# First pass of a two-pass transformer kernel: convolution in 32-by-32 tiles, and a new order of units, statistics and row tiles

## The diff under test

The convolution uses TensorE as sixteen tiles of 32x32. Its weights are diagonal blocks of 32x32, and one step (one tap) of 16 small matmuls serves four channel groups: tile (r, ci) multiplies rows 32r to 32r+31 of channel group 4g+ci and writes partitions 32ci to 32ci+31 of bank 4+r. The result stands in another order of channels, and the rows of Wc are put in that order on the host. There are two such groups per block, after channel groups 1 and 4. The 56 diagonal matrices of 128x128 are replaced by 56 of 32x32, made by one VectorE instruction.

TensorE and ScalarE go through the units of a block in a new order, with k and the two halves of the turned `h2` between the decay and gate products; all use bank pairs 0-1 and 2-3 in turn. The four row statistics of the next block stand behind the eight decays. The first row tile is mixed up to state 5 and the second up to k before the last states are waited for. The next block's rows are turned before the fourth row tile. Outside the blocks, the loads of x for block 1 wait for the memory weights, the casts of the expert weights move from second-pass blocks 0 to 5 to blocks 1 to 5, and three of the last weight pages are loaded earlier.

```diff
+UNITS = [("zz", 0), ("zz", 1), ("zz", 2), ("k", 0), ("zz", 3), ("zz", 4), ("h2", 0), ("zz", 5), ("h2", 1),
+         ("zz", 6), ("zz", 7)]
+MIX = [(0, 0, 16), (1, 0, 10), (0, 16, 18), (1, 10, 18), (2, 0, 18), (3, 0, 18)]
+LOC_AT = {2: (0, 0), 3: (0, 2), 5: (1, 0), 6: (1, 2)}
...
+            w.wait_ge(wmem_in, 48)
             for tt in range(TPF):
                 load_x(TPF + tt)
...
+            for i in range(2):
+                w.wait_ge(x1_out[i], 16 * NB)
+            w.wait_ge(xn_ready, NT - 2)
+            load_page(13)
             w.wait_ge(sh1_acc, 12)
             load_page(4)
+            w.wait_ge(x1_ready, NT)
+            load_page(15)
             x1_landed(w)
             w.wait_ge(xn_ready, NT)
-            w.wait_ge(x1_ready, NT)
-            for i in range(13, 16):
-                load_page(i)
+            load_page(14)
...
-                if b < 6:
-                    for i in range(3 * b, 3 * b + 3):
+                if 1 <= b <= 5:
+                    for i in range(18 * (b - 1) // 5, 18 * b // 5):
                         cast_page(i)
...
+            def convolve(F, g):
+                w.wait_ge(halo_ready, F + 1)
+                w.wait_ge(dve_setup, N_SETUP)
+                if g:
+                    w.wait_ge(loc_ready, F * DC + 4)
+                elif F > 0:
+                    w.wait_ge(mixed_ready, 2 * TPF * F)
+                for s in range(7):
+                    for ci in range(4):
+                        c = 4 * g + ci
+                        for r in range(4):
+                            rs = slice(32 * r, 32 * r + 32)
+                            i = pe.matmul(bank(4 + r)[32 * ci:32 * ci + 32, :], diags[rs, c * 7 + 6 - s],
+                                          hT[rs, c, HP - s:HP + FT - s], start=(s == 0), stop=(s == 6),
+                                          tile_position=(32 * r, 32 * ci))
+                i.then_inc(conv_acc, 1)
...
-                    for s in range(7):
-                        idx = c * 7 + (6 - s)
-                        i = pe.matmul(bank(4 + c % 2), diags[:, idx * P:(idx + 1) * P],
-                                      hT[:, c, HP - s:HP + FT - s], start=(s == 0), stop=(s == 6))
-                    i.then_inc(conv_acc, 1)
...
+                for u, (kind, c) in enumerate(UNITS):
+                    pair_emptied(F, u - 2)
+                    b0 = 2 * (u % 2)
+                    if kind == "zz":
...
+                        if c in (1, 4):
+                            convolve(F, c // 4)
...
+                for tt, k0, k1 in MIX:
+                    if tt == 3 and F + 1 < NB:
                         turn_x(F + 1)
+                    mix(F, tt, k0, k1)
...
                 for c in range(DC):
                     decay(F, c)
-                    if c % 2 == 1 and F + 1 < NB:
-                        row_stats((F + 1) * TPF + c // 2)
                 if F + 1 < NB:
-                    block_stats(F + 1)
+                    for tt in range(TPF):
+                        row_stats((F + 1) * TPF + tt)
                 for tt in range(TPF):
                     G = F * TPF + tt
                     w.wait_ge(hn_ready, G + 1)
                     own.step(v.scalar_tensor_tensor(xr[:, G % 8], xr[:, G % 8], R1c[:, G:G + 1], bcb[:],
                                                     ALU.mult, ALU.add))
-
-                own.sync()
-                for tt in range(TPF):
-                    G = F * TPF + tt
+                    if tt == 0 and F + 1 < NB:
+                        block_stats(F + 1)
+                    own.sync()
                     for hh in range(2):
                         w.wait_ge(comb_acc, 2 * G + hh + 1)
...
-                normed2(F * TPF)
-                if F + 1 < NB:
-                    take_x(F + 1)
-                for tt in range(1, TPF):
+                for tt in range(TPF):
+                    if tt == 2 and F + 1 < NB:
+                        take_x(F + 1)
                     normed2(F * TPF + tt)
...
-        "Wc": cont(inputs["L0_attn_Wc"]),
+        "Wc": cont(np.concatenate([wc[:D].reshape(2, 4, 4, 32, D).transpose(0, 2, 1, 3, 4).reshape(D, D), wc[D:]])),
```

More of the change, by code:

```diff
@@ L152, in build @@
         eye_b = keep.take("eye_b", [P, P], BF16)
+        eye_s = keep.take("eye_s", [P, 1, 32])
         ones_b = keep.take("ones_b", [1, P], BF16)
@@ L199, in build @@
         WkV = ab.take("WkV", [P, DC, DM], BF16)
-        diags = ab.take("diags", [P, DC * 7 * P], BF16)
+        diags = ab.take("diags", [P, DC * 7, 32], BF16)
+        ab.at = max(ab.at, top + 50 * KB)
         at_wc = ab.at
@@ L322, in build @@
         N_EYE = 1 + 1 + 2 + 1 + 2 + 1
-        N_SETUP = N_EYE + DC * 7 + 1
+        N_SETUP = N_EYE + 1 + 1
         wz_in = [sem(f"wz_in{i}") for i in range(2)]
@@ L337, in build @@
         h2T_acc = sem("h2T_acc"); h2T_ready = sem("h2T_ready")
-        mix_out = [sem(f"mix_out{i}") for i in range(8)]
+        mix_out = [sem(f"mix_out{i}") for i in range(4)]
         h2T_out = sem("h2T_out")
@@ L420, in load_x, with store_h2T @@
                 sp.dma_start(out=xr[:, G % 8], in_=rows(x_in, G)).then_inc(x_land[G % 8], 16)
+            def store_h2T(F):
+                w.wait_ge(h2T_ready, DC * (F + 1))
+                sp.dma_start(out=scr_h2T[F], in_=h2Tst[:]).then_inc(h2T_out, 16)
             def load_h2T(b):
@@ L426, in load_h2T @@
                 else:
-                    w.wait_ge(conv_acc, DC * NB)
+                    w.wait_ge(conv_acc, 2 * NB)
                     w.wait_ge(k_acc, 2 * NB)
@@ L461, in sync_program @@
                     w.wait_ge(mixed_ready, 2 * (G + 1))
-                    sp.dma_start(out=rows(scr_mix, G), in_=xr[:, G % 8]).then_inc(mix_out[G % 8], 16)
+                    sp.dma_start(out=rows(scr_mix, G), in_=xr[:, G % 8]).then_inc(mix_out[G % 4], 16)
                 if F + 2 < NB:
                     for G in range(F * TPF, (F + 1) * TPF):
-                        w.wait_ge(mix_out[G % 8], 16 * (G // 8 + 1))
+                        w.wait_ge(mix_out[G % 4], 16 * (G // 4 + 1))
                         w.wait_ge(h2_ready, G + 1)
                         load_x(G + 8)
-                w.wait_ge(h2T_ready, DC * (F + 1))
-                sp.dma_start(out=scr_h2T[F], in_=h2Tst[:]).then_inc(h2T_out, 16)
+                if F < NB - 1:
+                    store_h2T(F)
             def load_page(i):
@@ L490, in sync_program @@
                     load_chunk(n)
+                    if b == 0 and r == 8:
+                        store_h2T(NB - 1)
                     if b > 0 and r == 18:
@@ L513, in sync_program @@
             load_xs(3, xs[0][:])
+            for i in range(2):
+                w.wait_ge(x1_out[i], 16 * NB)
+            w.wait_ge(xn_ready, NT - 2)
+            load_page(13)
             w.wait_ge(sh1_acc, 12)
             load_page(4)
+            w.wait_ge(x1_ready, NT)
+            load_page(15)
             x1_landed(w)
             w.wait_ge(xn_ready, NT)
-            w.wait_ge(x1_ready, NT)
-            for i in range(13, 16):
-                load_page(i)
+            load_page(14)
             store_xnT(NB - 1)
+            w.wait_ge(h_acc, RANK_AT)
             w.wait_ge(logit_acc, NB)
@@ L626, in halo @@
                 if F:
-                    w.wait_ge(conv_acc, DC * F)
+                    w.wait_ge(conv_acc, 2 * F)
                 if F % NF:
@@ L720, in gpsimd_program @@
                         w.wait_ge(h2_ready, NT)
-                        for i in range(8):
-                            w.wait_ge(mix_out[i], 16 * TPF)
+                        for i in range(4):
+                            w.wait_ge(mix_out[i], 16 * NB)
                     pool.dma_start(out=zb[:, tt], in_=rows(scr_mix, G)).then_inc(mix_in[tt], 16)
@@ L790, in turn_x, with turn_h2 @@
                     b0 = (2, 3, 0, 1)[p]
[L791 to L794, removed]
+                    if F >= 1:
+                        w.wait_ge(sig_ready, 2 * DC * F)
+                    if F == 1:
                         w.wait_ge(Y_ready, 4)
                     turn_rows(hn, b0, p).then_inc(xT_acc, 1)
-            def turn_h2(F, b0s):
+            def turn_h2(F, q, b0s):
@@ L799, in turn_h2 @@
                 w.wait_ge(h2_ready, TPF * (F + 1))
[L800 to L806, removed]
+                for k, b0 in enumerate(b0s):
+                    turn_rows(h2, b0, 2 * q + k).then_inc(h2T_acc, 1)
@@ new lines, in pair_emptied @@
+            def pair_emptied(F, u):
+                if u < 0:
+                    return
+                kind, c = UNITS[u]
+                if kind == "zz":
+                    w.wait_ge(sig_ready, 2 * (F * DC + c) + 2)
+                elif kind == "k":
+                    w.wait_ge(kT_ready, 2 * (F + 1))
+                elif F:
+                    w.wait_ge(h2T_ready, DC * (F - 1) + 4 * c + 4)
+                else:
+                    pair_emptied(F, u - 2)
[15 more added lines that the diff above has]
```

(106 more changed lines are left out.)

## The computation

```
x: [16, 2048, 1024]; D = 1024, DM = 256, DF = 4096
a = layernorm(x);  h = rmsnorm(a)
local = sum_{j<7} shift(h, 6 - j) * conv_w[:, j]         # causal, per channel
decay = clip(sigmoid(h @ Wdecay), 0.05, 0.95);  gate = sigmoid(h @ Wgate)
cd = cumprod(decay);  state = cumsum(gate * h / max(shift(cd), 1e-7)) * cd * 0.1
mem = ((h @ Wk) @ M.T) @ Wmem * 0.1
mixed = a + concat(local, state, mem) @ Wc + bc
h2 = rmsnorm(mixed);  z = mixed + (silu(h2 @ Wg) * (h2 @ Wup)) @ Wdown
x1 = x + layernorm(z)
then a mixture of 8 experts (two per token, hidden 512) and a shared expert on layernorm(x1);
y = x1 + layernorm(expert sum)
```

## The kernel as it stood

| | before |
|---|---|
| time, median of 3 | 2635.63 us |
| profiled execution, its own time | 2642.85 us |
| its span, slowest core (1) | 2641.3 us |
| PE busy | 2506.5 us, 95% |
| DVE busy | 1086.2 us, 41% |
| ACT busy | 783.3 us, 30% |
| PE matmuls | 12906 |

### One profiled run, no edit

How to read it: one execution, slowest core, us unless ns; L and a number is a source line. 1 busy time by engine, 2 the same in 40 slices (tenths; PEclk the granted TensorE clock), 3 DMA queues, 4 the chain that set the end, 5 groups by cost and what they waited for, 6 DMA issues and landing times.

```text
span 2641.3 us, 37432 instructions; the slowest of 8 cores (2615.0 to 2641.3 us)
## 1 busy us (share of the span) xinstructions
PE 2506.5 (95%) x12906; PEld 1172.6 (44%) x12906; DVE 1086.2 (41%) x1765; ACT 783.3 (30%) x1242; POOL 466.8 (18%) x718
## 2 busy tenths in 40 slices
PE   4999999999999999999999999999999899999775
PEld 2444444444444444444444444444444455444321
DVE  5476666676111513314124242341331441255356
ACT  3455555554210110201102011011120344444322
POOL 2011111000100110101102011020110344355334
PEclk9999999999999999999999999999999999999886
DMA  9598888611964597796997989876685756699887
GB/s 180 100 142 124 142 141 141 113 58 61 251 178 175 195 248 222 221 229 212 217 239 236 204 236 212 227 259 238 229 265 207 236 178 178 207 298 299 251 287 262
DMA packets 152516, 534.65 MB, mean 202 GB/s; under 512 B 15623, under 2 KB 63367, under 8 KB 121232
## 3 DMA queue, kind: packets, MB, share of 16 engines
q1 hardware_dynamic: 64656, 354.14, 42.7%
q0 software_dynamic: 87392, 176.02, 33.3%
q10 hardware_dynamic: 288, 2.10, 0.2%
HBM read 471.76 MB, written 160.43 MB: 239 GB/s over the span
## 4 chain that ended last, share of the span: by engine, by line
PE 85%; DMA 8%; issue 2%; DVE 1%; another core or an unknown queue 1%; POOL 1%; ACT 1%; SPq 1%; DVEq 0%; POOLq 0%; ACTq 0%
PE pp L951 33%; PE pp L975 16%; PE pp L890 9%; PE pp L846 8%; PE pp L1079 4%; PE pp L857 4%; PE pp L1054 4%; DMA scr_y<-yev,DST 3%; PE pp L783 1%; DMA yb2L<-scr_y 1%; PE pp L865 1%; PE pp L1027 1%; PE pp L1036 1%; DMA ring<-scr_w 1%
## 5 line engine op out<-in xcount | busy, mean ns | idle before, releaser
L951 PE MATMUL pp<-h2Tin,ring 128*128 128x512 bf16 x4096 | 891.7, 380 | 10.0 <-DMA ring<-scr_w 9.1
L951 PEld LDWEIGHTS pp<-h2Tin,ring 128*128 128x128 bf16 x4096 | 401.1, 98 | 495.5 <-issue 18.1
L1595 ACT ACTIVATE slu<-pp 128x512 f32<-128x512 f32 x256 | 152.8, 597 | 1041.9 <-PE pp L951 1041.4
L975 PE MATMUL pp<-ring,gT 128*128 128x512 bf16 x2048 | 443.4, 379 | 0.0
L1393 DVE TENSOR_TENSOR gT<-slu,pp 128x512 bf16<-128x512 f32 x256 | 175.9, 687 | 578.2 <-PE pp L951 564.4
L975 PEld LDWEIGHTS pp<-ring,gT 128*128 128x128 bf16 x2048 | 199.7, 98 | 239.8
L1405 DVE TENSOR_TENSOR zb<-zb,pp 128x512 f32<-128x512 f32 x64 | 44.0, 687 | 374.3 <-PE pp L975 374.3
L1079 PE MATMUL pp<-page,hgT 128*128 x624 | 154.7, 393 | 27.7 <-ACT yev L1623 18.4
L691 POOL TENSOR_SCALAR rz<-mvz 128x1 f32<-128x1 f32 x32 | 7.1, 221 | 919.0 <-DVE mvz L1236 918.9
L1054 PE MATMUL pp<-page,xgT 128*128 x624 | 149.2, 382 | 0.0
L846 PE MATMUL pp<-hT,WdV 128*128 128x512 bf16 x512 | 122.0, 381 | 2.6 <-ACT hT L1501 2.6
(11 more groups left out here) (209 smaller groups left out, 2593.8 us busy)
## 6 DMA issues: line engine op xcount, KB each, us to landing
ring<-scr_w SPq DMA_DIRECT2D x192, 1024.0 KB, 9.1
xr<-x SPq DMA_DIRECT2D x32, 512.0 KB, 9.1
scr_mix<-xr SPq DMA_DIRECT2D x32, 512.0 KB, 4.2
zb<-scr_mix POOLq DMA_DIRECT2D x32, 512.0 KB, 13.9
xb<-x POOLq DMA_DIRECT2D x32, 512.0 KB, 8.0
scr_e<-W POOLq DMA_DIRECT2D x16, 1024.0 KB, 71.7
scr_x<-zb POOLq DMA_DIRECT2D x32, 512.0 KB, 6.9
page<-scr_e SPq DMA_DIRECT2D x16, 1024.0 KB, 7.0
```

What stands on the lines that cost most here:

```text
L951: i = pe.matmul(bank(2 * (fc % 2) + kind), wv[:, kc, (fc % 4) * P:(fc % 4 + 1) * P], src[:, kc, :], start=(kc == 0), stop=(kc == DC - 1))
L975: i = pe.matmul(bank(4 + tt), gT[:, 8 * q + fc, tt * P:(tt + 1) * P], wv[:, fc, :], start=(q == 0 and fc == 0), stop=(q == 3 and fc == 7))
L1595: s.activation(slu[fc % 2][:], bank(2 * (fc % 2)), AF.Silu).then_inc(silu_ready, 1)
```

## Measured

The kernel now needs 0.62% more time.

The changed kernel takes 2656.3 us, the median of 11 runs, beside 2638.12 us for 11 runs of the kernel before. The ratio is 1.0062, with a 95% interval of 1.0033 to 1.0090: about 16 us slower, where 43 us faster was forecast. (Runs in which one half of the chip was held at a lower clock are in the medians, but not in the ratio.)

What follows compares the result with a forecast made beforehand. The prediction took TensorE's work as the first pass's limit, then VectorE's chain once the convolution shrank. Gains of 26 + 7 + 4 + 6 = 43 us from 2635.6 gave 2592 us, range 2568 to 2622.

Steps and rivals of the forecast that it cites:

- I expect 0.3 to 0.5 us per step of sixteen small matmuls: First-pass convolution: 14 steps per block were to cost 4 to 7 us instead of 12.1, saving 5 to 8 us.
- VectorE takes part of it back: First-pass blocks: decays, four row statistics, GpSimd's powers and the first row tile's sum were to end near 56.5 us.
- a block settles near 73.5 us: First-pass blocks 1 to 6: each was to gain about 4.3 us, 26 us in all.
- The last block gains some 7: Last block of the first pass: with no next statistics, it was to gain some 7 us.
- Block 0, perhaps 4: First block of the first pass: held by weights arriving from DRAM that share the queues less, perhaps 4 us gained.
- The earlier page loads remove most of a 9.0 us wait, 6 us: End of the run: earlier page loads were to remove most of a 9.0 us wait, say 6 us.

## Afterwards

### Why the prediction was wrong

**Two steps failed.** A block of the first pass was to settle near 73.5 us, and blocks 1 to 6 took 78.8 us in the mean, so the first pass gained nothing where 37 us were forecast: that is the larger part of the miss. And moving the casts was priced at nothing, and it made the kernel slower than before.

**The main cause of the slower time: the casts.** The forecast had no term for moving the eighteen casts of expert weights from six blocks of the second pass to five. Blocks 4 and 5 there, the ones that matter, now have four casts instead of three on GpSimd's DMA queue. In the profiled executions the second pass went from 1392.8 to 1404.8 us in the mean of the cores and from 1396.1 to 1420.0 us on the slowest. On that core TensorE waited 15.5 us for VectorE, which waited 19.6 us for residual rows, and 16.6 us for a weight chunk that stood in SyncE's queue behind the end of the casts. With the casts alone put back, the second pass took 1386.7 us and the kernel 2633.55 us, beside 2643.84 for the kernel before timed with it, a ratio of 0.9951 (0.9916 to 0.9986) instead of 1.0062 (1.0033 to 1.0090). The casts moved alone, in the kernel before, brought both waits (11.4 and 11.5 us on one core) and 5 us in the second pass's mean; its time, ratio 1.0032 (0.9989 to 1.0076), would not have shown it. So the casts need the rest of the change beside them for their full price.

**"I expect 0.3 to 0.5 us per step of sixteen small matmuls": 0.24 us.** A group of seven steps took 1.71 us, so the convolution costs a block 3.4 us instead of 12.1. That part of the change did nearly what it could: 3.5 times, where 14 steps for 56 matmuls allow 4. The Trainium skill, "TensorEngine Tiling (Array Packing)", section "Theoretical Speedup", gives up to 4 times for one dimension of at most 32 and up to 16 with both; here both are 32, but each diagonal matrix keeps four of its sixteen blocks, so that 4 is the bound. The Trainium skill says on the same page, under "Key Properties", that a change of tiling mode drains the engine; the trace fits that at a small price: the last eight full matmuls ahead of a group take 1.82 us (537.47 to 539.29) instead of 1.73, 0.09 us more.

**"VectorE takes part of it back": all of it.** The forecast let VectorE's chain (eight decays, four row statistics, a wait for GpSimd, the first row tile's sum) set the block. The mechanism was right, and so was its time for that sum, 56.5 us after the block's start, where 57.5 was measured. The step from there to "a block settles near 73.5 us" was mis-sized: even the best block took 76.2 us. The sum ended 1.0 us later, and what TensorE does behind it took 18.7 us instead of 17. Of these 1.7 us, 1.3 are the clock: behind each wait of 3.6 to 5.1 us for the sum the granted clock fell to half, and 16 matmuls took 4.9 to 6.6 us instead of 3.6; the forecast had no clock term. So a block gained at most 1.6 us instead of 4.3.

Two runs show that this chain sets the block. Where TensorE was made 8.6 us quicker in the old order, the block gained at most 0.6 (77.2 to 77.7 us, for 77.8). And where three short statistics operations, which wait for GpSimd, moved behind the sum in the new order, blocks 1 to 6 went from 78.9 to 75.5 us in the mean and the first pass became 19.5 us shorter. But the chain isn't VectorE's alone: its decays wait for TensorE's products. With full matmuls in the new order, in two bursts of 28, VectorE ran dry behind them and blocks took 83.6 to 85.4 us. So the new order cost what the small matmuls won: with both, the best blocks came out 1.6 us under the old ones.

**What was left out of blocks 1 to 6: stalls in TensorE's own instruction stream.** In the changed kernel every core lost 4 to 16 us, 9.6 in the mean, to idle times of up to 7.8 us that nothing but the stream ended. They lie in a group of small matmuls or up to 5.1 us behind one, in blocks 1, 3 and 4. With full matmuls in the same places there was none over 0.5 us, and with the small matmuls alone put into the kernel before there was one of 5.3 to 6.4 us on each core. So the small matmuls bring them, with 2,688 more instructions (1344 matmuls and as many weight loads). That the supply of instructions runs short is the likely reading, and no run shows it. Together: the six blocks were to gain 26 us and took 472.6 us in the mean of the cores (465.3 to 478.8), where 467.3 was the time before: 5 us lost.

**"The last block gains some 7": right.** It went from 76.7 to 68.2 us in the mean; it has no next statistics to wait for.

**"Block 0, perhaps 4": no.** It took 93.7 us in the mean for 91.3, and started its products at 40.2 us for 39.7. Its row tiles wait for the last weights, as before (3.3 us at 98.9 on one core instead of 2.5 at 97.0), so eight microseconds less of convolution buy nothing there.

**"The earlier page loads remove most of a 9.0 us wait, 6 us": the wait, yes.** On the slowest core 3.3 us of it are left. But the other cores had 5.8 to 8.9 us before and have 0.9 to 4.8, and the experts' stage as a whole went from 415.8 to 414.8 us in the mean: 1 us of the 6 reached the time.

In sum the first pass was to gain 37 us and gained nothing (675.0 to 674.6), and the second pass, which the forecast left alone, lost 12 in the mean and 24 from the slowest core of one kernel to that of the other.

### What to carry to other kernels

A shortened engine gains only up to the next chain through the others: add up that chain, with its waits for a small engine such as GpSimd, before and after the move, and allow for a slower clock behind each new wait. Here moving three short statistics operations behind the first sum brought 19.5 us of first pass; the quicker convolution brought 7.8 us put alone into the kernel before. Read the lines of a diff that only move DMA work as carefully as the arithmetic: one more cast in a block came with row loads of up to 37.6 us instead of 14.2, and putting the casts back took the kernel from 0.6% slower to 0.5% faster.

### What was unexpected of the hardware

- The clock falls on waits of only a few microseconds. View by windows of 2.5 us on core 7 of the changed kernel (window; busy us and count of PE, PEld, DVE, ACT, POOL; granted clock; DMA share; GB/s), over the wait that ended at 589.90:

```profile
587.30:589.80 2.50, 0.00 (x0) 0.00 (x0) 1.81 (x6) 1.32 (x2) 0.67 (x2) 0.86 0.00 0
589.80:592.30 2.50, 2.40 (x6) 0.90 (x7) 2.33 (x3) 2.50 (x3) 0.00 (x0) 0.50 0.51 210
592.30:594.80 2.50, 2.50 (x12) 1.13 (x11) 1.42 (x2) 1.86 (x3) 0.33 (x2) 0.96 0.51 210
```

  The engine was idle for 4.76 us, then was granted 1.2 GHz (0.50 of full speed) in the window after it, and 0.96 in the next. From 135 to 640 us the mean granted clock is 0.96, for 1.00 in the kernel before. Waits of 0.7 us brought no such stretch; waits of 2.8 to 3.7 us did in some blocks and not in others.
- Sixteen 32x32 matmuls with their weight loads follow each other in 0.244 us, 15 ns for each pair, for as long as a group of 112 lasts.
- Some of those bursts are broken or followed, up to 5.1 us later, by idle times of TensorE of up to 7.8 us that full matmuls in the same places did not have.
- A cast of 1024 KB on GpSimd's queue took up to 148.2 us from issue to landing with up to four in a row, and up to 118.2 us with three (the kernel before; 100.7 in the changed kernel with the casts put back).
